# A software pipeline's first batch runs one iteration sooner, with two new stage orders

## The chip, the cores and the metric

The kernel runs on one core of a Trainium2 chip. The core has a matrix engine (TensorE, PE in the profile; its weight loads are PEld), a vector engine (VectorE, DVE), an activation engine (ScalarE, ACT), a general one (GpSimd, POOL) and a queue that here only starts transfers (SyncE, SP). Each executes its own instructions strictly in order and waits on semaphores for the others. The metric is device time of one execution in microseconds (us).

## The reference

Input x is (4, 2048, 256), four batches of 2048 tokens. Four layers follow, each added to the residual after a layer norm:

```
x = x + ln(softmax_attention(ln(x)))            # 16 heads of 16, q and k scaled per head
x = x + ln(channel_mix(ln(x)))                  # r = sigmoid(xr Wr), k = relu(xk Wk)^2, r * (k Wv)
x = x + ln(linear_attention_block(ln(x)))       # 8 heads, elu+1 features, then h = gelu(.. w1 + b1) w2 + b2
x = x + ln(silu(x Wg) * (x Wu)) Wd ..           # weights are integers / 127
```

The linear attention sums k v over all tokens of a batch, so its second half (from the message on) can begin only when the first half has seen a whole batch.

## The kernel before

**Two programs.** `softmax_attention` computes the first layer, and in its gaps the front part of the later layers for the first batch (four chunks of 512 tokens, `EARLY = 4`). Then `later_layers` does all the rest for 16 chunks (`NC`), of which chunks 0 to 3 already have their front part in DRAM. The change touches only the order in `later_layers`.

**Streams.** The stages of a chunk are grouped into eight streams (`STAGES`, L1106), and stream s treats chunk `it - SHIFT[s]` in iteration `it` (L1104): a software pipeline of 21 iterations, 0 to 20.

- `0`: load the attention result, add, normalise (`in0`, `in1`, `in2`, L1644 to L1660), keep a copy (`keep_x1`, L1564).
- `1`: turn the tokens (`mix`, L1356, L1505, L1662), the products r, k, val (L1361 to L1380), `f`, `x2`, `n2`, `u` on VectorE (L1679 to L1712).
- `2`: turn u, products k, v, q with exponentials (L1382 to L1406, L1715 to L1731), the sum `kv` (L1408, L1733).
- `l`: `load_msg` on SP (L1241), `diag` on VectorE, which spreads the batch's sums into a block matrix (L1739).
- `m`: message matmul `msg` (L1417, L1749), `y`, `yT` (L1768, L1427, L1540).
- `a`, the GELU network: `load_x2`, `b2` on POOL (L1289), `fc0`, `fc1` (L1432, L1545), `proj0` to `proj3` (L1443), and on VectorE `o` (L1779), the residual and its statistics.
- `b`, the gated network: `x4`, `n4` (L1786, L1795), `nT` (L1449), `n4_low`, six `up` (L1454, L1574, L1804) with `high` and `low` halves, four `down` (L1471).
- `c`: `ffn` statistics and `out` (L1823, L1830).

Streams 0, 1, 2 run chunks 4 to 15 only (`FIRST_CHUNK`), in iterations 0 to 11, 1 to 12, 2 to 13. Streams l, m, a, b, c run all 16 chunks, from iterations 1, 2, 3, 4 and 5 on.

**Orders.** What each engine does within an iteration is written out by hand in `PE_ORDER`, `ACT_ORDER` and `DVE_ORDER` (L1113 to L1127); POOL follows VectorE's order, SP one order for all (L1128). `phase_of` (L1143) chooses which: `thin` while only 0, 1, 2, l, m run, `all` as long as one of 0, 1, 2 runs beside later streams, `drain` after that. `run` (L1150) executes the stages of the streams that are there; `loops` (L1137) cuts the iterations into stretches with the same streams. A stretch of one iteration is straight code, a longer one a hardware loop; the full iterations 6 to 11 are such a loop.

**Shared banks.** TensorE's results go to eight banks, used by many stages in turn: 0 and 1 for all turned tiles and q, 2 and 3 and 4 and 5 for r, k, val, v, messages, gates and down, 6 and 7 for fc and proj. `free_01`, `free_23` and so on (L1330 to L1354) wait until the last reader of a bank is through. `mix` on TensorE, for instance, waits for `n1_done` and for the last q's `q_done`; `mix_r` waits for `ffn_read`, given by `out`.

**Tail.** Iteration 18 is the last with the GELU network (chunk 15), beside the gated network of chunk 14; iteration 19 has the gated network of chunk 15 alone, iteration 20 its `ffn` and `out`. In the `drain` order of VectorE, `o` stands behind all `up` and `low`.

Of the kernel before, what the change touches and what calls it, by code (L numbers as in the profile page):

```python
# [52 lines left out]
NC = B * T // N  # L53
# [25 lines left out]
EARLY = 4  # L79
# [89 lines left out]
def softmax_attention(nc, x_in, rot, ent, floats, ints, rows, weight_mem, row_mem, narrow, ident, heads_out, W, x2_dram, n2_dram, q_dram, kv_sums, layer_sem):  # L169
# [932 lines left out]


SHIFT = {"0": -EARLY, "1": 1 - EARLY, "2": 2 - EARLY, "l": LEAD, "m": LEAD + 1, "a": LEAD + 2, "b": LEAD + 3, "c": LEAD + 4}  # L1104
FIRST_CHUNK = {stream: EARLY if stream in "012" else 0 for stream in SHIFT}
STAGES = {"0": "load_in in0 in1 in2 keep_x1", "1": "mix mix_r mix_k val f x2 n2 u", "2": "uT k k_low k_feat v q q_low q_feat kv", "l": "load_msg diag", "m": "msg y yT",  # L1106
          "a": "load_x2 b2 fc0 fc1 proj0 proj1 proj2 proj3 o",
# [2 lines left out]
STREAM = {stage: stream for stream, stages in STAGES.items() for stage in stages.split()}  # L1110
# [3 lines left out]
    "fill": "mix uT k mix_r q mix_k val v kv".split(),  # L1114
    "all": "fc0 mix fc1 uT mix_k mix_r nT val up0 up1 proj0 up2 up3 proj1 msg proj2 up4 up5 proj3 v k down0 yT down1 down2 q kv down3".split(),
    "thin": "msg mix uT q v mix_k mix_r val k kv yT".split(),
    "drain": "fc0 fc1 nT proj0 up0 up1 proj1 up2 up3 proj2 msg proj3 up4 up5 down0 yT down1 down2 down3".split()}
ACT_ORDER = {
    "fill": "mix uT k mix_r mix_k q v keep_x1".split(),
    "all": "fc0 mix fc1 uT mix_k mix_r nT keep up0 up1 high0 high1 up2 up3 high2 high3 up4 up5 high4 high5 v k yT q keep_x1".split(),  # L1120
    "thin": "mix uT v mix_k mix_r q k keep_x1 yT".split(),
    "drain": "fc0 fc1 keep nT up0 up1 high0 high1 up2 up3 high2 high3 up4 up5 high4 high5 yT".split()}
DVE_ORDER = {
    "fill": "mix k_low in0 k_feat q_low in1 q_feat f in2 x2 kv n2 u".split(),
    "all": "ffn x4 b2 mix out n4 in0 n4_low f up0 up1 low0 low1 x2 up2 up3 low2 low3 msg n2 up4 up5 low4 low5 u y k_low o k_feat in1 q_low in2 q_feat kv diag".split(),
    "thin": "msg mix y in0 q_low in1 f q_feat x2 k_low n2 k_feat in2 u kv diag".split(),
    "drain": "x4 b2 ffn n4 out n4_low up0 up1 low0 low1 up2 up3 low2 low3 msg up4 up5 low4 low5 y o diag".split()}  # L1127
SP_ORDER = dict.fromkeys(PE_ORDER, "load_in load_msg load_x2 x2 n2 q_feat out".split())  # L1128

# [4 lines left out]
    (2 * KC, "mix_step")) for name in names.split()]  # L1134


def loops():  # L1137

    cuts = sorted({shift + n for s, shift in SHIFT.items() for n in (FIRST_CHUNK[s], FIRST_CHUNK[s] + 1, NC)})
    return [(a, b, [s for s, shift in SHIFT.items() if shift + FIRST_CHUNK[s] <= a < shift + NC]) for a, b in zip(cuts, cuts[1:])]  # L1140


def phase_of(streams):  # L1143
    first, last = set("012"), set("lmabc")
    if "0" in streams and set("012lm") >= set(streams):
        return "thin"
    return "drain" if first.isdisjoint(streams) else "fill" if last.isdisjoint(streams) else "all"


def run(eng, orders, stages):  # L1150


    def once(it, first, streams):
        phase = phase_of(streams)
        place = {stage: i for i, stage in enumerate(PE_ORDER[phase])}

        def counter(here):
            def chunks_past(there):
                shift = SHIFT[STREAM[there]]
                if first < shift + FIRST_CHUNK[STREAM[there]]:  # L1160
                    return FIRST_CHUNK[STREAM[there]]
                if first >= shift + NC:
                    return NC
                return it - shift + chunks_past.before(there)
            chunks_past.before = lambda there: place.get(there, -1) < place.get(here, -1)
            return chunks_past

        for stage in orders[phase]:
            if stage in stages and STREAM[stage] in streams:
                stages[stage](it - SHIFT[STREAM[stage]], counter(stage))  # L1170

    for first, end, streams in loops():
        if end - first == 1:
            once(first, first, streams)
        else:
            with eng.Fori(first, end) as it:
                once(it, first, streams)
# [737 lines left out]
```

## Time and profile before

| | us |
|---|---|
| median of 3 runs (3211.13 to 3213.09) | 3212.5 |
| the profiled execution's own time | 3212.55 |
| its span in the profile | 3210.7 |
| TensorE busy / ScalarE busy / VectorE busy | 2925.7 / 2332.2 / 1481.2 |
| mean granted clock of TensorE, share of full speed | 0.982 |
| first program | to about 2012 |
| later layers, iterations 0 to 20 | from about 2012 to the end |

Times in the trace count from the span's start. The page has one line for each engine, and the costliest groups of instructions with their line in the kernel, count, busy time and mean duration. In a timeline, equal instructions that follow each other are merged into one row with their count, and a number in brackets is the engine's idle time before the row, with what ended it. TensorE's clock is granted at 2.4 GHz (1.00) or 1.2 GHz (0.5); the column PEclk is its mean over a stretch. Matmuls overlap, so that their busy times may add up to a little more than their distance.

### The profile page before, as it was taken

The page shows a single profiled execution, that of the slowest core. Times are in us where ns is not written, and L with a number is a line of the kernel's source. Part 1 is how long each engine was busy: PE and PEld are TensorE (multiplying, and loading weights), DVE is VectorE, ACT ScalarE, POOL GpSimd, SP SyncE. Part 2 cuts the span into 40 slices and gives each one's busy share as a digit, 9 for nine tenths or more (in the row PEclk, how much of TensorE's full clock was granted, in tenths as well). Part 3 has the DMA queues.
Part 4 walks back from the last instruction along what each step waited for, and adds up shares of the span by engine and source line. Part 5 has one row for each costly group of instructions (what it writes and reads, how often), then busy time and mean ns, then how long its engine had stood idle before and what let it go on. Part 6 is the DMA issues. An engine that isn't in the chain of part 4 may idle for free. (4 is left out here: it accounts for less than half of the span.)

```text
span 3210.7 us, 48004 instructions
## 1 busy us (share of the span) xinstructions
PE 2925.7 (91%) x18048; PEld 1172.8 (37%) x18048; DVE 1481.2 (46%) x3536; ACT 2332.2 (73%) x2586; POOL 214.9 (7%) x193
## 2 busy tenths in 40 slices
PE   1998998999999999999999999489999999999986
PEld 0221221222222222222222222266666666666654
DVE  6221220322441333232421311668888888866574
ACT  2999999999999999999999999223343334333332
POOL 0000000000000000000000000111111111111110
PEclk9999999999999999999999999699999999999998
DMA  3411111311211221111210110221122111111010
GB/s 115 141 41 36 59 39 36 101 37 35 89 37 35 83 68 42 57 42 43 69 55 28 45 42 21 81 66 53 53 78 66 59 59 59 46 56 50 26 47 21
DMA packets 125601, 177.69 MB, mean 55 GB/s; under 512 B 42248, under 2 KB 100616, under 8 KB 125128
## 3 DMA queue, kind: packets, MB, share of 16 engines
q1 hardware_dynamic: 122392, 172.53, 16.7%
q8 instruction: 140, 2.29, 0.3%
q10 hardware_dynamic: 2992, 2.23, 0.2%
q14 instruction: 77, 0.63, 0.1%
HBM read 107.62 MB, written 67.11 MB: 54 GB/s over the span
## 5 line engine op out<-in xcount | busy, mean ns | idle before, releaser
L717 ACT ACTIVATE probs<-ps 128x1024 f32<-128x1024 f32 x2048 | 1894.4, 1173 | 87.0 <-PE ps L456 83.6
L585 PE MATMUL ps<-probs,vals 128*32 128x512 f32 x8192 | 1094.2, 607 | 0.0
L456 PE MATMUL ps<-qT,kT 64*128 64x512 f16 x4096 | 730.3, 387 | 109.8 <-DMA kT<-split_dram 28.1
L456 PEld LDWEIGHTS ps<-qT,kT 64*128 64x128 f16 x4096 | 173.5, 93 | 1152.0 <-ACT probs L717 1025.3
L872 DVE COPY sums<-ps 128x512 f32<-128x512 f32 x64 | 44.3, 692 | 502.3 <-PE ps L585 502.3
L585 PEld LDWEIGHTS ps<-probs,vals 128*32 128x32 f32 x8192 | 162.0, 108 | 294.2 <-issue 232.8
L1310 PE MATMUL layers_ps<-yT,weight_mem 128*128 128x512 f32 x512 | 227.6, 595 | 11.2 <-ACT hT L1551 10.0
L1316 PE MATMUL layers_ps<-weight_mem,hT 128*128 128x256 f32 x1024 | 231.5, 380 | 0.0
L1578 ACT ACTIVATE gate<-layers_ps 128x512 f32<-128x512 f32 x96 | 57.3, 597 | 224.9 <-PE layers_ps L1464 224.8
L1316 PEld LDWEIGHTS layers_ps<-weight_mem,hT 128*128 128x128 f32 x1024 | 193.0, 190 | 29.8
L1464 PE MATMUL layers_ps<-n4T,weight_mem 128*128 128x512 f16 x768 | 176.7, 384 | 7.3 <-DVE n4T L1801 7.3
L1551 ACT ACTIVATE hT<-layers_ps,weight_mem 128x512 f32<-128x512 f32 x128 | 86.5, 686 | 112.5 <-PE layers_ps L1310 112.3
L1310 PEld LDWEIGHTS layers_ps<-yT,weight_mem 128*128 128x128 f32 x512 | 94.2, 190 | 126.1 <-issue 103.8
L791 DVE TENSOR_SCALAR qk<-ps,q_factor 128x512 f32<-128x512 f32 x32 | 24.0, 750 | 227.5 <-PE ps L447 227.3
L1464 PEld LDWEIGHTS layers_ps<-n4T,weight_mem 128*128 128x128 f16 x768 | 75.8, 99 | 96.8 <-DVE n4T L1801 7.7
L1480 PE MATMUL layers_ps<-weight_mem,gated 128*128 128x256 f16 x768 | 90.4, 273 | 14.0 <-DVE gated L1818 14.0
L1586 ACT ACTIVATE gated<-gate 128x512 f16<-128x512 f32 x96 | 59.0, 627 | 49.6 <-DVE gate L1811 49.5
L1811 DVE SCALAR_TENSOR_TENSOR gate<-layers_ps,gate 128x512 f32<-128x512 f32 x96 | 63.9, 689 | 63.6 <-PE layers_ps L1464 63.0
L1282 POOL TENSOR_TENSOR rstd_x<-ve_x,neghalf_k 128x4 f32<-128x4 f32 x56 | 61.3, 1095 | 470.8 <-DVE ve_x L1633 470.8
L1316 PE MATMUL layers_ps<-weight_mem,uT 128*128 128x256 f32 x384 | 85.1, 379 | 1.5 <-issue 1.5
L1480 PEld LDWEIGHTS layers_ps<-weight_mem,gated 128*128 128x128 f16 x768 | 74.6, 98 | 26.5 <-issue 8.7
L1627 DVE BATCH_NORM_STATS2 stats_x<-x 128x6 f32<-128x256 f32 x224 | 78.7, 414 | 1.9
(224 smaller groups left out, 2607.6 us busy)
## 6 DMA issues: line engine op xcount, KB each, us to landing
split_dram<-parts SPq DMA_DIRECT2D x28, 768.0 KB, 3.7
qT<-split_dram SPq DMA_DIRECT2D x126, 128.0 KB
kT<-split_dram SPq DMA_DIRECT2D x126, 128.0 KB
heads_dram<-result SPq DMA_DIRECT2D x64, 128.0 KB, 7.4
q_in<-q_dram SPq DMA_DIRECT2D x16, 512.0 KB, 3.3
n_in<-n_dram SPq DMA_DIRECT2D x16, 512.0 KB, 3.4
x_in<-x_dram SPq DMA_DIRECT2D x16, 512.0 KB, 5.2
out_dram<-y_out SPq DMA_DIRECT2D x16, 512.0 KB, 4.3
```

Of the source, the lines that this page charges most:

```text
L456: last = nc.tensor.matmul(SCORES[slot][:, n * BANK:(n + 1) * BANK], kT[buf][rows, j * P:(j + 1) * P], qT[buf][rows, q0:q0 + BANK], start=T ...
L585: mm = nc.tensor.matmul(ACC[32 * c:32 * c + 32, :], vals[buf][:, j, :], probs[:, j % PROBS, c * BANK:(c + 1) * BANK], start=(j == 0), stop ...
L717: nc.scalar.activation(probs[:, j % PROBS, half * T // 2:(half + 1) * T // 2], SCORES[slot_of(at)], ACT.Exp, scale=OPERAND_SCALE ** -2).th ...
L1282: pool.tensor_tensor(rstd[l][:, :], ve[l][:, :], neghalf[:, :], ALU.pow).then_inc(sem("rstd_" + l), 1)
L1310: last = nc.tensor.matmul(dst, w[:, k, i * P:(i + 1) * P], x[:, k, :], start=(k == 0), stop=(k == kk - 1))
L1316: last = nc.tensor.matmul(dst, x[:, k, blk * P:(blk + 1) * P], w[:, k, :], start=(k == 0), stop=(k == kk - 1))
L1464: last = nc.tensor.matmul(ps[:, a + i, :], W16[w][:, k, m * P:(m + 1) * P], n4T16[:, p, k, :], start=(p == k == 0), stop=(p == 1 and k == ...
L1480: last = nc.tensor.matmul(dst, gated16[:, p, k, blk * P:(blk + 1) * P], W16["wd"][:, k, :], start=(p == k == 0), stop=(p == 1 and k == M2 ...
L1551: A(hT[:, i, :], ps[:, 6 + i % 2, :], ACT.Gelu, bias=W["b1"][:, 0, i:i + 1]).then_inc(sem("gelu_done"), 1)
L1586: A(gated16[:, 0, m, :], gate[:, m % 2, :], ACT.Copy).then_inc(sem("gated_high"), 1)
L1627: ins = V.bn_stats(stats[l][:, k, :], src(k))
L1811: V.scalar_tensor_tensor(dst, ps[:, up_bank(m) + 1, :], DEQUANT / NORM_SCALE * HIDDEN_SCALE if exact16 else DEQUANT, gate[:, m % 2, :], AL ...
```

## The change

Streams l, m, a, b, c get two spans: chunks 0 to 3 (the first batch, whose front part exists beforehand) with a shift smaller by one, the others as before. Each of these streams then pauses for one iteration between chunk 3 and chunk 4: l in iteration 4, m in 5, a in 6, b in 7, c in 8. Two iterations get orders of their own: `no_gelu` (iteration 6) and `tail` (iteration 18). `loops` and the counter of finished chunks follow the spans. The iterations that change, with the chunk of each stream:

| iteration | before | after |
|---|---|---|
| 0 | 0(4) | 0(4) l(0) |
| 1 | 0 1 l(0) | 0 1 l(1) m(0) |
| 2 | 0 1 2 l(1) m(0) | 0 1 2 l(2) m(1) a(0) |
| 3 | 0 1 2 l m a(0) | 0 1 2 l m a(1) b(0) |
| 4 | 0 1 2 l m a b(0) | 0 1 2 m a b(1) c(0) |
| 5 | all streams | without m |
| 6 | all streams | without a, order `no_gelu` |
| 7 | all streams | without b |
| 8 | all streams | without c |
| 18 | a(15) b(14) c(13), order `drain` | the same, order `tail` |

Iterations 9 to 11 remain as a loop; 0 to 8 are straight code.

```
 SHIFT = {"0": -EARLY, "1": 1 - EARLY, "2": 2 - EARLY, "l": LEAD, "m": LEAD + 1, "a": LEAD + 2, "b": LEAD + 3, "c": LEAD + 4}
+SOONER = 1
...
 PE_ORDER:
+    "no_gelu": "mix uT q mix_k mix_r nT val up0 up1 up2 up3 msg up4 up5 v k down0 yT down1 down2 kv down3".split(),
+    "tail": "fc0 fc1 nT proj0 proj1 proj2 proj3 up0 up1 up2 up3 up4 up5 down0 down1 down2 down3".split(),
...
 ACT_ORDER:
+    "no_gelu": "mix uT q mix_k mix_r nT keep up0 up1 high0 high1 up2 up3 high2 high3 up4 up5 high4 high5 v k yT keep_x1".split(),
+    "tail": "fc0 fc1 keep nT up0 up1 high0 high1 up2 up3 high2 high3 up4 up5 high4 high5".split(),
...
 DVE_ORDER:
+    "no_gelu": "mix q_low ffn q_feat out x4 n4 in0 n4_low f up0 up1 low0 low1 x2 up2 up3 low2 low3 msg n2 up4 up5 low4 low5 u y k_low in1 k_feat in2 kv diag".split(),
+    "tail": "x4 b2 ffn n4 out n4_low o up0 up1 low0 low1 up2 up3 low2 low3 up4 up5 low4 low5".split(),
...
+def spans(stream):
+    if stream in "012":
+        return [(EARLY, NC, SHIFT[stream])]
+    return [(0, EARLY, SHIFT[stream] - SOONER), (EARLY, NC, SHIFT[stream])]
...
 def phase_of(streams):
     first, last = set("012"), set("lmabc")
     if "0" in streams and set("012lm") >= set(streams):
         return "thin"
+    if "0" in streams and "b" in streams and "a" not in streams:
+        return "no_gelu"
+    if set("abc") == set(streams):
+        return "tail"
     return "drain" if first.isdisjoint(streams) else "fill" if last.isdisjoint(streams) else "all"
...
-                stages[stage](it - SHIFT[STREAM[stage]], counter(stage))
+                stages[stage](it - streams[STREAM[stage]], counter(stage))
```

## Rows read from the trace of the kernel before

**Rows 1.** The page: engines, and the groups of fc (L1310) and proj (L1316).
```profile
PE 2925.7 (91%) x18048; PEld 1172.8 (37%) x18048; DVE 1481.2 (46%) x3536; ACT 2332.2 (73%) x2586; POOL 214.9 (7%) x193
...
L1310 PE MATMUL layers_ps<-yT,weight_mem 128*128 128x512 f32 x512 | 227.6, 595 | 11.2 <-ACT hT L1551 10.0
L1316 PE MATMUL layers_ps<-weight_mem,hT 128*128 128x256 f32 x1024 | 231.5, 380 | 0.0
```

**Rows 2.** Windows, one per iteration (2 to 6, 8): length, busy of each engine, clock.
```profile
2069.69:2117.37 47.68, 33.81 (x137) 26.21 (x137) 40.17 (x103) 10.14 (x10) 8.47 (x7) 0.81 0.28 82
2117.37:2179.65 62.28, 57.80 (x232) 40.41 (x233) 39.48 (x116) 16.10 (x18) 7.09 (x7) 0.95 0.12 43
2179.65:2251.80 72.15, 71.40 (x338) 49.64 (x337) 58.93 (x153) 28.52 (x35) 10.63 (x10) 1.00 0.20 59
2251.80:2325.10 73.30, 71.45 (x338) 49.62 (x337) 63.77 (x167) 28.52 (x35) 12.28 (x11) 1.00 0.20 58
2325.10:2398.79 73.69, 71.45 (x339) 49.65 (x337) 64.14 (x167) 28.47 (x35) 12.06 (x11) 1.00 0.22 65
...
2473.25:2547.66 74.41, 71.45 (x339) 49.63 (x337) 64.32 (x167) 28.48 (x35) 12.18 (x11) 1.00 0.21 63
```

**Rows 3.** VectorE's timeline in iteration 6: lag, slowed pair, the four waits, `o`.
```profile
2329.40 0.16 DVE L1746 COPY kv_diag<-kv_sums 32x2 f32<-32x2 f32 x1
...
2338.41 3.38 DVE L1674 SCALAR_TENSOR_TENSOR xk<-n1T,weight_mem,xk 128x512 f32<-128x512 f32 x2
...
2352.45 1.23 DVE L1801 SCALAR_TENSOR_TENSOR n4T<-layers_ps,n4T 128x1024 f16<-128x1024 f32 x1 [2.49 <-ACT n4T L1559]
2354.77 1.22 DVE L1682 SCALAR_TENSOR_TENSOR r_gate<-r_gate,layers_ps 128x1024 f32<-128x1024 f32 x1 [1.09 <-PE layers_ps L1316]
...
2370.39 0.17 DVE L1755 TENSOR_SCALAR denom<-layers_ps 128x16 f32<-128x16 f32 x1 [1.92 <-PE layers_ps L1424]
...
2387.74 1.23 DVE L1718 TENSOR_SCALAR k_feat<-layers_ps 128x1024 f32<-128x1024 f32 x1 [0.83 <-PE layers_ps L1316]
2388.89 1.22 DVE L1782 TENSOR_TENSOR o<-layers_ps,o 128x1024 f32<-128x1024 f32 x1
...
2392.19 1.22 DVE L1722 SCALAR_TENSOR_TENSOR k_feat<-layers_ps,k_feat 128x1024 f32<-128x1024 f32 x1
```

**Rows 4.** Timeline of iterations 1 and 2: the first mix, the first message.
```profile
2034.05 0.88 DVE L1670 TENSOR_SCALAR xk<-n1T,one_minus_mu 128x512 f32<-128x512 f32 x2 [3.13 <-ACT n1T L1508]
...
2069.69 3.86 PE L1424 MATMUL layers_ps<-kv_diag,q_in 128*128 128x132 f32 x16 [17.93 <-DVE kv_diag L1746]
...
2073.59 0.17 DVE L1755 TENSOR_SCALAR denom<-layers_ps 128x16 f32<-128x16 f32 x1 [4.00 <-PE layers_ps L1424]
...
2079.71 0.88 DVE L1670 TENSOR_SCALAR xk<-n1T,one_minus_mu 128x512 f32<-128x512 f32 x2 [0.28 <-issue]
```

**Rows 5.** Timeline of TensorE: the same forms at either clock, and idle time before.
```profile
2086.87 3.60 PE L1310 MATMUL layers_ps<-xk,weight_mem 128*128 128x512 f32 x8
...
2168.54 1.09 PE L1304 MATMUL layers_ps<-ident,y 128*128 128x128 f32 x8 [1.89 <-DVE y L1776]
2171.82 6.21 PE L1310 MATMUL layers_ps<-uT,weight_mem 128*128 128x512 f32 x8 [2.19 <-issue]
...
2866.60 5.20 PE L1464 MATMUL layers_ps<-n4T,weight_mem 128*128 128x512 f16 x16 [2.38 <-DVE n4T L1801]
...
2950.15 3.62 PE L1464 MATMUL layers_ps<-n4T,weight_mem 128*128 128x512 f16 x16
2956.19 1.47 PE L1480 MATMUL layers_ps<-weight_mem,gated 128*128 128x256 f16 x12 [2.43 <-DVE gated L1818]
2959.30 1.09 PE L1304 MATMUL layers_ps<-ident,y 128*128 128x128 f32 x8 [1.64 <-DVE y L1776]
```

**Rows 6.** Timeline of iteration 19: `x4`, then `nT` of chunk 15.
```profile
3165.23 1.38 DVE L1638 TENSOR_SCALAR x<-o,mv_o,rstd_o 128x256 f32<-128x256 f32 x4 [1.19 <-POOL rstd_o L1282]
...
3173.45 1.97 PE L1304 MATMUL layers_ps<-ident,n 128*128 128x128 f32 x8 [7.25 <-DVE n L1638]
```

More of the change, by code:

```diff
@@ L1134 @@
     (2 * KC, "mix_step")) for name in names.split()]
+def spans(stream):
+    if stream in "012":
+        return [(EARLY, NC, SHIFT[stream])]
+    return [(0, EARLY, SHIFT[stream] - SOONER), (EARLY, NC, SHIFT[stream])]
 def loops():
-    cuts = sorted({shift + n for s, shift in SHIFT.items() for n in (FIRST_CHUNK[s], FIRST_CHUNK[s] + 1, NC)})
-    return [(a, b, [s for s, shift in SHIFT.items() if shift + FIRST_CHUNK[s] <= a < shift + NC]) for a, b in zip(cuts, cuts[1:])]
+    cuts = set()
+    for s in SHIFT:
+        for first, end, shift in spans(s):
+            cuts |= {shift + first, shift + end}
+        first, _, shift = spans(s)[0]
+        cuts.add(shift + first + 1)
+    cuts = sorted(cuts)
+    return [(a, b, {s: shift for s in SHIFT for first, end, shift in spans(s) if shift + first <= a < shift + end}) for a, b in zip(cuts, cuts[1:])]
 def phase_of(streams):
@@ L1158, in chunks_past @@
             def chunks_past(there):
[L1159 to L1164, printed above, removed]
+                s = STREAM[there]
+                if s in streams:
+                    n = it - streams[s]
+                    return n + chunks_past.before(there)
+                return max([FIRST_CHUNK[s]] + [end for _, end, shift in spans(s) if shift + end <= first])
             chunks_past.before = lambda there: place.get(there, -1) < place.get(here, -1)
```

## The prediction

> **What bounds the kernel now.** I read the page first: TensorE is busy 2925.7 of 3210.7 us, VectorE 1481.2 [rows 1]. That is an average over two programs, so I next cut the later layers, where the change lies, into their loop iterations, one window from the first matmul of the GELU network to the next (iteration 2: from its first message matmul) [rows 2]. The reader should compare two columns. From iteration 4 on TensorE is busy 71.4 of 72.2 to 74.4 us, but VectorE is busy 64 of the same 74: two engines are nearly full, and the time creeps from 73.30 to 74.41 while TensorE's work stays at 71.45. Iterations 2 and 3 have holes: TensorE works 33.8 of 47.7 and 57.8 of 62.3 us, at a mean clock of 0.81 and 0.95. The change fills such holes and opens others, so everything hangs on how long the thinned iterations become.
>
> **VectorE's real load.** "Busy" leaves out the small steps between dependent instructions. In iteration 6 (73.69 us) VectorE waited for others only four times, 2.49 + 1.09 + 1.92 + 0.83 = 6.33 us, and lost 3.38 - 1.42 = 1.96 us on one pair of multiply-adds that normally takes 1.42 and coincides with the b2 addition on POOL [rows 3]. So its own work is 73.69 - 6.33 - 1.96 = 65.4 us. Of this the GELU stream has only `o`, from 2388.89 to 2392.19, 3.3 us. An iteration without the GELU network therefore still holds 62.1 us of VectorE work, although TensorE loses 28.7 of its 71.45 us (227.6 / 16 for fc plus 231.5 / 16 for proj) [rows 1]. This is the main number of the forecast.
>
> **The change, part by part.** No work is added or removed: it is the same 16 chunks and 21 iterations. Streams l, m, a, b, c of chunks 0 to 3 move one iteration up; iterations 4 to 8 each lose one of them.
>
> *Iterations 0 and 1.* `diag` of chunk 0 now follows `in2` on VectorE, which was free at 2034.05 - 3.13 = 2030.92 [rows 4]; with 1.1 us it ends at 2032.0. TensorE's msg comes first in the thin order, 3.86 us at the low clock, so until 2035.9; VectorE's msg takes 2079.71 - 2073.59 = 6.1 us, so its mix of chunk 4 starts at 2042.0 instead of 2034.05: 8 us later, and the chain behind it (r, k, val, f, x2) too. `y` (3.4 us) is hidden in VectorE's wait for val. But TensorE's next iteration no longer waits for that chain's end: it starts with fc0, which needs only yT of chunk 0. ScalarE copies that behind keep_x1, which waits for x2; with the 8 us that makes 2069.2, against 2069.69 before: -0.5 us.
>
> *Iteration 2* gets the streams 0, 1, 2, l, m, a, exactly those of iteration 3 before, so 62.28 us. It begins after 8 us without matmuls, where iteration 3 began at full clock; a drop costs 1.6 us (16 matmuls 5.20 against 3.62) to 2.6 (8 wide ones 6.21 against 3.60) [rows 5]; I add 2.0. *Iteration 3* equals the old iteration 4 (72.15), *iteration 4* the old 5 (73.30) [rows 2].
>
> *Iteration 5* lacks m: msg (3.86 at half clock, 1.9 at full [rows 4]) and yT (1.09 [rows 5]) leave TensorE, so 73.30 - 3.0 = 70.3. VectorE loses 9 us, but in front of k_low, where it waits for TensorE anyway.
>
> *Iteration 6*, without a. VectorE enters it late: before, diag ends at 2329.56, 4.5 us after the boundary [rows 3]; without yT the boundary comes 0.9 sooner, 5.4. Until now fc0 covered this lag. The new order starts with mix, which waits for n1 and for banks that q_feat still reads: TensorE idles about 3.8 us. From there VectorE sets the pace: 5.4 lag + 62.1 work + waits. The waits, by the order: 0.6 for the copied n1T; 1.3 for q (uT, its copy and q take 5.9 us after n1T, VectorE's mix 4.7); 1.2 for x4's rstd from POOL, as in the 1.19 before x4 [rows 6]; 1.4 for val, which the order puts behind nT, which needs n4; 0.8 for msg, which needs all gate banks read; 0.9 for kv: 6.2. TensorE ends 0.4 before VectorE: 5.4 + 62.1 + 6.2 - 0.4 = 73.3 us at full clock. TensorE then has gaps of some 4 us before mix, before nT (n4 late) and before msg. The trace has a drop after 1.89 + 2.19 us of idleness, and none after 2.43 + 1.64 [rows 5], so below nothing to three drops. I take three, since these gaps are single and longer: q and val 1.6 each, msg 1.9 (3.86 against half of it): 78.4 us. Bounds: 62.1, if lag and waits vanish; 82, if each drop costs 2.6 and one more falls on kv.
>
> The Trainium skill, "TensorE: Matmul & The Clock Gate" (Part 1, HAM oscillation), says that waits between bursts of matmuls put the clock back to half, again at each recurrence; it speaks against this change. By that rule the three drops are paid in full (78.4); by the drain iterations' rows alone none would be (73.3).
>
> *Iteration 7*, without b, is the old iteration 3 with ffn and out in VectorE's wait for val: 62.28; without its late drop (6.21 instead of 3.6) 59.7. *Iteration 8*, without c, is the old iteration 4: 72.15.
>
> *Behind it* the iterations 9 and 10 stand where 5 and 6 stood, with less lag: 2 x 74.41 - 73.30 - 73.69 = 1.8 us less [rows 2].
>
> *Tail order.* Four proj in a row put `o` (3.3 us) before the gates' reads instead of behind them. Gates and down then end 0.7 us later, but x4 of the last chunk starts at 3161.5 instead of 3165.23 [rows 6]; ffn, which stands before n4, now waits for down (until 3167.0), so nT starts at 3170.6 instead of 3173.45: -2.9 us. Its wait of 7.25 before becomes 3.6, so I leave the low clock there as it is.
>
> *Queues.* The moved loads (three of 512 KB a chunk) are issued by SP one iteration sooner, behind the same waits as in the old iteration 3; stores queued behind load_msg are due later than msg. POOL's b2 addition moves to where VectorE idles. Both at nothing, with 0 to 2 us if a store is held up. The longer straight code replaces three turns of the loop: nothing either, since straight iterations are no slower than looped ones [rows 2].
>
> **Sum.** Old iterations 2 to 8: 2547.66 - 2069.69 = 477.97 us. New: 62.28 + 2.0 + 72.15 + 73.30 + 70.3 + 78.4 + 62.28 + 72.15 = 492.9, so +14.9; with -0.5, -1.8 and -2.9 it is +9.7. The profiled execution took 3212.55 (span 3210.7), the median is 3212.5: 3222.2 us. Break-even lies at 68.7 us for iteration 6. A measurement here can tell some 0.2%, 6.4 us, from no change: 3206.1 to 3218.9.
>
> **Rivals.**
> *The clock holds.* The gaps of iterations 6 and 7 cost no drops, as in the drain: 5.1 and 2.6 us less, 3214.5, no difference. For it: the 2.43 + 1.64 row; against: the 1.89 + 2.19 row.
> *VectorE loses its lag.* In iteration 6 the lag of 5.4 and all waits are absorbed, leaving the 62.1 of work: 16.3 us less, 3205.9, faster. It decides from 62.3 us for iteration 6 down. For it: q_low, ffn and q_feat stand before x4 in the order, so there is work to fill waits with. Against: VectorE executes in order and mix cannot start before q_feat has read its banks.
> *TensorE bounds it.* Iteration 6 falls to TensorE's 71.45 - 28.7 plus the 1.9 it idles now, 44.6 us: 33.8 less, 3188.4, much faster. Against: 62.1 us of VectorE work don't fit. The Trainium skill, "Perfetto Trace Analysis" (Identifying the Most-Contended Engine), would have one look at the engine with the highest occupancy, here TensorE, which leads to this rival.
> That the orders aren't used is excluded: iteration 6 alone has streams 0 and b without a, iteration 18 alone a, b, c.
>
> **How the numbers follow.** The forecast 0.61, with 3216 to 3230 as its own range (iteration 6 from 73 to 82, iteration 2's drop 0 to 2.6); the clock holds 0.27; the lag lost 0.08; TensorE bounds it 0.03; some 0.01 for anything worse. The range from 3207 to 3230 leaves out the two fast rivals and the worst tail. Slower by over 0.2%: most of the forecast's case, 0.59; within: 0.30; faster: 0.11.
>
> **What would show it.** Right: iteration 6 (the one stretch with gates but without GELU activations) takes 73 to 82 us with TensorE busy about 45 to 50 and VectorE over 58; the clock there is under 1.00; iteration 2 close to 64; nT of the last chunk 2 to 3 us sooner against the end of proj. Wrong: iteration 6 under 68.7 us, or a start of iteration 2 away from 2069 by several us.

## The result, and the profile after

The changed kernel takes 3222.12 us (median of 9 runs, 3219.67 to 3223.72), the one before on the same chip 3212.6 (9 runs): a ratio of 1.0032, 95% interval [1.0024, 1.0041]. It is 0.32% slower, a little over the 0.2% that the prediction took as the least that can be told from no change. The forecast was 3222.2 us.

The profiled execution of after took 3221.08 us (span 3219.3), that of before 3212.55 (3210.7). The engines on the page of after, against [rows 1]:

```profile
PE 2938.5 (91%) x18048; PEld 1178.0 (37%) x18048; DVE 1478.0 (46%) x3536; ACT 2334.2 (73%) x2587; POOL 214.3 (7%) x193
```

The counts of matmuls and of VectorE's instructions are the same, so no work came or went. TensorE is busy 12.8 us longer with the same matmuls, as a lower clock would make it. Where, the windows show. These are iterations 2 to 8 of after, each from the first fc matmul to the next (5 ends with its last `down`, as 6 has no fc); columns: length, then busy time (and number of instructions) of TensorE, weight load, VectorE, ScalarE, POOL, then the granted clock and the DMA's busy share and GB/s. They answer to [rows 2].

```profile
2066.66:2130.47 63.81, 59.73 (x233) 41.25 (x233) 46.20 (x132) 16.22 (x18) 10.74 (x9) 0.93 0.22 67
2130.47:2203.44 72.97, 71.39 (x338) 49.64 (x337) 59.77 (x153) 28.53 (x35) 11.43 (x10) 1.00 0.19 58
2203.44:2276.73 73.29, 71.45 (x338) 49.65 (x337) 63.76 (x167) 28.54 (x35) 12.29 (x11) 1.00 0.15 44
2276.73:2346.23 69.50, 68.64 (x314) 46.86 (x312) 53.33 (x132) 27.54 (x34) 10.35 (x9) 1.00 0.21 69
2346.23:2428.85 82.62, 57.76 (x243) 38.70 (x242) 64.01 (x170) 24.00 (x28) 9.31 (x9) 0.79 0.26 77
2428.85:2491.48 62.63, 58.16 (x234) 40.46 (x233) 43.85 (x125) 16.30 (x19) 10.64 (x9) 0.95 0.13 43
2491.48:2563.28 71.80, 71.40 (x339) 49.66 (x338) 58.64 (x152) 28.35 (x35) 10.56 (x9) 1.00 0.23 67
```

One line stands out. Iteration 6 lacks 28.7 of some 71 us of TensorE's work, takes 82.62 us, and its clock is 0.79. VectorE's 64.01 us are as many as in iteration 4, though it has no `o`: it enters the iteration with work of the one before, as the first of these two rows shows (the last copy of `diag` of iteration 5, and that of iteration 6).

```profile
2351.42 0.16 DVE L1769 COPY kv_diag<-kv_sums 32x2 f32<-32x2 f32 x1
...
2428.98 0.16 DVE L1769 COPY kv_diag<-kv_sums 32x2 f32<-32x2 f32 x1
```

The next question is what VectorE waits for there. Its waits in iteration 6 of after (waiting instruction, releaser, us in total, times, longest):

```profile
DVE q L1750 <- PE layers_ps L1333: 5.5, 1, 5.5
DVE denom L1778 <- PE layers_ps L1447: 3.3, 1, 3.3
DVE kv_sums L1759 <- PE layers_ps L1436: 2.4, 1, 2.4
DVE xk L1693 <- ACT n1T L1531: 1.8, 1, 1.8
DVE n L1661 <- POOL rstd_x L1305: 1.2, 1, 1.2
DVE r_gate L1705 <- PE layers_ps L1339: 1.2, 1, 1.2
DVE gate L1834 <- PE layers_ps L1487: 0.6, 1, 0.6
DVE n4T L1824 <- ACT n4T L1582: 0.2, 1, 0.2
```

Together 16.0 us (16.04 from the unrounded idle times of the timeline). The length less the waits is 82.62 - 16.04 = 66.6 us, the number to keep for the experiments. It is VectorE's own line, its busy time and the small steps between: that the two add up to the length is so by the way they are counted, and no proof by itself. What the experiments can show is which of the two parts a change acts on. Of the rows, xk waits for the copied n1T, n for x4's rstd, r_gate for val, denom for msg; none waits for a transfer. The three longest waits are for TensorE, and TensorE's timeline of the same stretch shows why (idle time before a row in brackets):

```profile
2350.31 1.94 PE L1327 MATMUL layers_ps<-ident,n 128*128 128x128 f32 x8 [3.92 <-DVE q L1754]
...
2356.77 6.73 PE L1333 MATMUL layers_ps<-uT,weight_mem 128*128 128x512 f32 x8 [1.42 <-ACT uT L1548]
...
2370.07 5.23 PE L1339 MATMUL layers_ps<-weight_mem,xr 128*128 128x256 f32 x16 [3.13 <-DVE y_out L1661]
2378.54 1.10 PE L1327 MATMUL layers_ps<-ident,n 128*128 128x128 f32 x8 [3.24 <-DVE n L1661]
2379.47 3.62 PE L1339 MATMUL layers_ps<-weight_mem,k_act 128*128 128x256 f32 x16
...
2395.83 3.86 PE L1447 MATMUL layers_ps<-kv_diag,q_in 128*128 128x132 f32 x16 [4.82 <-DVE gate L1834]
2402.35 6.05 PE L1487 MATMUL layers_ps<-n4T,weight_mem 128*128 128x512 f16 x16 [2.66 <-issue]
...
2424.02 3.47 PE L1436 MATMUL layers_ps<-v_ones,k_feat 128*128 128x130 f32 x16 [3.53 <-issue]
```

The eight wide matmuls of q took 6.73 us, against 3.60 at full clock [rows 5]; the granted clock in their stretch is 0.54, so they ran at the 1.2 GHz level for nearly their whole length, in place of 2.4 GHz. `mix` (1.94 for 1.09), part of mix_r (5.23 for 3.62), msg (3.86), the `up4` behind it (6.05 for 3.62) and kv (3.47) ran low too; `val` (3.62), though 3.24 us of idleness stand ahead of nT, did not.

The start of the second program and the tail. VectorE's mix and TensorE's timeline of after, iteration 1 and the first matmul of iteration 2, against [rows 4]:

```profile
2040.00 0.88 DVE L1693 TENSOR_SCALAR xk<-n1T,one_minus_mu 128x512 f32<-128x512 f32 x2
...
2044.50 5.87 PE L1333 MATMUL layers_ps<-xk,weight_mem 128*128 128x512 f32 x8 [8.84 <-DVE xr L1697]
...
2066.66 6.31 PE L1333 MATMUL layers_ps<-yT,weight_mem 128*128 128x512 f32 x7 [8.51 <-ACT yT L1566]
```

And TensorE in iterations 18 and 19 of after, against [rows 6]:

```profile
3146.06 14.08 PE L1339 MATMUL layers_ps<-weight_mem,hT 128*128 128x256 f32 x64
...
3182.75 1.97 PE L1327 MATMUL layers_ps<-ident,n 128*128 128x128 f32 x8 [3.56 <-DVE n L1661]
```

All four `proj` run in one piece (64 matmuls), and the wait ahead of the last nT is 3.56 us where it was 7.25.

**Where the time went.** The first program ended 1.76 us sooner in the profiled execution of after (VectorE clears `n1T` at 2012.29, before at 2014.05), so lengths are compared, not times. From there to iteration 2: 54.37 us, before 55.64 (-1.27). Iterations 2 to 8: 2563.28 - 2066.66 = 496.62 us, before 477.97 (+18.65). Iterations 9 to 12: 73.69, 73.91, 73.89 and 73.48, together 294.97, before 298.64 (-3.67). About half of that is one slow turn of the old loop, iteration 10:

```profile
2622.07:2698.16 76.09, 73.14 (x338) 50.23 (x337) 64.31 (x167) 28.48 (x35) 12.16 (x11) 0.98 0.20 62
```

TensorE is busy 73.14 us there, where its neighbours have 71.45 with the same matmuls. Iterations 13 to 17: the same. From the start of iteration 18 to the end: 88.6, before 91.94 (-3.35). With the -1.76 these make +8.6, the difference of the spans. The second program by itself is 10.36 us longer. The -1.76 is chance: in the thirteen traces kept, the first program, which is the same in all, ends between 2009.57 and 2014.41 us.

### The profile page after: what moved, and what is told of

Read it like the earlier page. It is cut to its first block and busy times, and to the rows that moved or that the text cites. A ratio compares the mean times of both kernels' runs of the same rounds, so it can differ in the third digit from the quotient of the medians.

```text
span 3219.3 us, 47638 instructions
## 1 busy us (share of the span) xinstructions
PE 2938.5 (91%) x18048; PEld 1178.0 (37%) x18048; DVE 1478.0 (46%) x3536; ACT 2334.2 (73%) x2587; POOL 214.3 (7%) x193
## 5 line engine op out<-in xcount | busy, mean ns | idle before, releaser
L1561 ACT ACTIVATE q<-q 128x1024 f32<-128x1024 f32 x12 | 12.7, 1057 | 96.8 <-DVE q L1750 96.8
```

## The experiments

The theory: iteration 6 runs at VectorE's pace, its own work plus its waits, and the waits are longer than they must be because gaps of TensorE bring down its clock. Rivals: VectorE is not what limits it, but TensorE's chain at the low clock; or the special order itself is at fault; or the loss lies elsewhere (ramp, tail). Each kernel ran beside the kernel before on the same chip; a ratio is to that.

### The tail order alone, and all but the tail order

The kernel before with the rows `"tail"` of the three orders and their two lines in `phase_of`:

```
     if "0" in streams and set("012lm") >= set(streams):
         return "thin"
+    if set("abc") == set(streams):
+        return "tail"
```

> The kernel before with the new order for iteration 18 alone. If the tail order gives what the prediction's tail step says, 2.9 us less than before: about 3209.7 us, with nT of the last chunk 1 to 3 us sooner after the last proj and its wait near 3.6 instead of 7.25 us. If ffn and down simply take the place of o, no difference (3212.6).

Measured: 3208.27 us (11 runs) against 3212.84, ratio 0.9988 [0.9979, 0.9997].

The changed kernel without these two lines, so that iteration 18 has the old `drain` order:

> The changed kernel with the old order for iteration 18, so the earlier start and the no_gelu order alone. If the parts add up, 3 us above the changed kernel: about 3225 us. If the tail order's gain hangs on the rest, the two kernels are equal (3222).

Measured: 3225.05 us (5 runs), ratio 1.0038 [1.0024, 1.0051].

What follows: by the medians the tail order brings 4.6 us by itself and 2.9 us (3225.05 - 3222.12) inside the change, but the first interval leaves 1 to 7 us open, and the second pair can't be told apart by its runs (1.0038 [1.0024, 1.0051] and 1.0032 [1.0024, 1.0041]). The traces are sharper: from the start of iteration 18 to the end it is 91.94 us before and 91.6 in the changed kernel without the two lines, against 89.2 with the tail order alone and 88.6 in the change, so 2.7 and 3.0 us, in one execution each. It is a small gain of its own, and everything else in the change costs some 12 us (3225.05 against 3212.84).

### Iteration 6 in the general order

```
-    if "0" in streams and "b" in streams and "a" not in streams:
-        return "no_gelu"
```

> The changed kernel with the general order in iteration 6 instead of its own. My theory: VectorE sets that iteration whatever the order, and the own order spends its first microseconds waiting (for mix and for q); the general order lets VectorE do ffn and x4 there, so iteration 6 takes 74 to 80 us instead of 82.6 and the total 3215 to 3220. Rival: the own order is needed, because q comes last in the general one; then iteration 6 takes 85 us or more and the total is above 3224.

Measured: 3214.73 us (10 runs), ratio 1.0008 [0.9998, 1.0017]; iteration 6 took 74.57 us, near the lower end of the theory's 74 to 80. VectorE's waits in that iteration:

```profile
DVE n4T L1822 <- ACT n4T L1580: 4.8, 1, 4.8
DVE denom L1776 <- PE layers_ps L1445: 3.3, 1, 3.3
DVE r_gate L1703 <- PE layers_ps L1337: 1.1, 1, 1.1
...
```

What follows: the order written for this iteration is 7.4 us worse than the order it replaces (3222.12 against 3214.73). The wait of 5.5 us for q is gone, since q stands at the end, where VectorE has other work. The clock of the iteration is 0.79 as before, so the low clock alone does not make 82 us.

### A quarter of VectorE's block work in iteration 6

In the norms' statistics and applications, u and y, for that one iteration, VectorE does one block of 128 tokens and leaves out the other three:

```
-                for k in range(K4):
+                for k in range(1 if LEAN[0] else K4):
```

> The changed kernel where, in iteration 6 alone, VectorE treats one of the four blocks of 128 tokens in its norm statistics, norm applications, u and y (the other three blocks are left out). That takes about 19 us of VectorE work away and leaves TensorE's work, the waits and every semaphore as they are. My theory, VectorE bounds iteration 6: it falls from 82.6 to 64 to 69 us and the total to about 3205 to 3209. Rival, TensorE at its low clock bounds it: iteration 6 stays above 78 us and the total above 3217.

Measured: 3210.78 us (10 runs), ratio 0.9995 [0.9985, 1.0004]; iteration 6 took 70.49 us. Neither forecast held: it fell well below the 78 us of the rival, but not to 64 to 69. VectorE is busy 46.47 us in it (64.01 after). Two of its waits there:

```profile
DVE gate L1836 <- PE layers_ps L1489: 3.3, 3, 2.2
...
DVE k_feat L1743 <- PE layers_ps L1341: 2.2, 1, 2.2
```

What follows: VectorE's work is on the path, since 17.5 us less of it gave 12.1; but it is not the whole path. 5.4 us came back as waits, most of it for TensorE in these two rows, which were 0.6 and nothing in the change. TensorE, at a clock of 0.81 there, is next in line, close behind.

### The clock held in iteration 6

Matmuls without use (fp16, 128x512, into a bank that `proj` left free) ahead of mix, mix_r, nT, msg, up4 and kv:

```
-    "no_gelu": "mix uT q mix_k mix_r nT val up0 up1 up2 up3 msg up4 up5 v k down0 yT down1 down2 kv down3".split(),
+    "no_gelu": "warm0 mix uT q mix_k warm1 mix_r warm2 nT val up0 up1 up2 up3 warm3 msg warm4 up4 up5 v k down0 yT down1 down2 warm5 kv down3".split(),
...
+            WARM = {"warm0": 15, "warm1": 10, "warm2": 16, "warm3": 16, "warm4": 6, "warm5": 10}
```

> The changed kernel with idle matmuls (their result is never read) in iteration 6, ahead of mix, r, nT, msg, up4 and kv, where TensorE waits, so that its clock stays up; the work, the order and VectorE are as in the changed kernel. My theory: the low clock makes VectorE wait longer for q and msg and delays val, u and kv, worth 5 to 8 us: iteration 6 takes 74 to 78 us instead of 82.6, the total 3214 to 3218, and the rest of it is VectorE's. Rival, the clock alone makes iteration 6 long: it falls under 68 us. Rival, the clock is off the path: it stays at 82 us or gets longer.

Measured: 3215.8 us (10 runs), ratio 1.0011 [1.0002, 1.002]; iteration 6 took 74.67 us, inside the theory's 74 to 78. Its window, then VectorE's waits:

```profile
2347.06:2421.73 74.67, 62.91 (x316) 39.42 (x313) 63.77 (x169) 24.07 (x28) 9.31 (x9) 0.98 0.28 85
```

```profile
DVE q L1759 <- PE layers_ps L1333: 1.5, 1, 1.5
DVE denom L1787 <- PE layers_ps L1447: 1.4, 1, 1.4
DVE n L1670 <- POOL rstd_x L1305: 1.2, 1, 1.2
DVE r_gate L1714 <- PE layers_ps L1339: 1.2, 1, 1.2
DVE k_feat L1750 <- PE layers_ps L1339: 1.0, 1, 1.0
DVE kv_sums L1768 <- PE layers_ps L1436: 0.9, 1, 0.9
DVE xk L1702 <- ACT n1T L1540: 0.9, 1, 0.9
...
```

What follows: with 73 matmuls more on TensorE the iteration is 7.95 us shorter, at a clock of 0.98 in place of 0.79 (q takes 3.67 us). The waits fall from 16.0 to 8.3 us, by 7.7; the length less the waits is 66.4 us, as in the change (66.6). This is the clearest reading of the study: the clock acts on what VectorE waits and leaves its own line as it is, while leaving out block work cut that line, and the length with it. The clock is not held everywhere: `v` and `k` took 8.83 us, 7.10 in the change, from which the 1.0 for k_feat comes; so 7.95 is what these idle matmuls gave back, not the whole price.

### VectorE's order in iteration 6

`ffn` and `x4` go first, and `out` ahead of q_feat, so that VectorE works while TensorE makes q:

```
-    "no_gelu": "mix q_low ffn q_feat out x4 n4 in0 n4_low f up0 up1 low0 low1 x2 up2 up3 low2 low3 msg n2 up4 up5 low4 low5 u y k_low in1 k_feat in2 kv diag".split(),
+    "no_gelu": "ffn x4 mix q_low out q_feat n4 in0 n4_low f up0 up1 low0 low1 x2 up2 up3 low2 low3 msg n2 up4 up5 low4 low5 u y k_low in1 k_feat in2 kv diag".split(),
```

> The changed kernel where VectorE's order in iteration 6 begins with ffn, x4, mix, q_low, out, q_feat, n4 instead of mix, q_low, ffn, q_feat, out, x4, n4; TensorE's and ScalarE's own orders stay, q near the front. If VectorE's first waits are what the own order loses, iteration 6 takes 71 to 75 us, as with the general order (74.6) or a little less, and the total is 3211 to 3216. If TensorE's order is at fault, it stays above 80 us.

Measured: 3213.21 us (10 runs), ratio 1.0001 [0.9991, 1.001]; iteration 6 took 72.84 us, both as forecast. VectorE's waits in it:

```profile
DVE denom L1778 <- PE layers_ps L1447: 3.0, 1, 3.0
DVE kv_sums L1759 <- PE layers_ps L1436: 2.5, 1, 2.5
DVE r_gate L1705 <- PE layers_ps L1339: 1.1, 1, 1.1
DVE n4T L1824 <- ACT n4T L1582: 0.3, 1, 0.3
```

6.9 us of waits, 72.84 - 6.9 = 65.9 again. Moving three names in one order returns 8.9 us of the kernel's time (3222.12 - 3213.21), nearly the whole loss. q still runs below full clock (5.06 us), but nobody waits for it.

### The order and the held clock together

The edits of the two runs above in one kernel:

```
 PE_ORDER:
+    "no_gelu": "warm0 mix uT q mix_k warm1 mix_r warm2 nT val up0 up1 up2 up3 warm3 msg warm4 up4 up5 v k down0 yT down1 down2 warm5 kv down3".split(),
 DVE_ORDER:
+    "no_gelu": "ffn x4 mix q_low out q_feat n4 in0 n4_low f up0 up1 low0 low1 x2 up2 up3 low2 low3 msg n2 up4 up5 low4 low5 u y k_low in1 k_feat in2 kv diag".split(),
```

> The changed kernel with VectorE's new order for iteration 6 and with the idle matmuls that hold the clock there, both at once (iteration 6 took 82.6 us in the changed kernel, 72.8 with the order alone, 74.7 with the idle matmuls alone). Theory: two different losses, the lower clock on TensorE's own stretches and the waits between the engines, so they add in part; what is left is VectorE's own work of 62 to 64 us and the waits at the ends: iteration 6 takes 66 to 70 us and the kernel 3207 to 3211 us. Rival: both remove the same waits of VectorE for TensorE; then iteration 6 takes 71.5 to 74 us and the kernel 3212 to 3215 us.

Measured: 3217.81 us (11 runs), ratio 1.0015 [1.0006, 1.0024]; iteration 6 took 76.44 us. Neither forecast held: with both cures the iteration is longer than with either. The first of VectorE's waits, and TensorE ahead of nT, tell why:

```profile
DVE n4T L1833 <- ACT n4T L1591: 5.9, 1, 5.9
...
2372.13 3.62 PE L1514 MATMUL layers_ps<-weight_mem 128*128 128x512 f16 x16
2375.58 1.04 PE L1327 MATMUL layers_ps<-ident,n 128*128 128x128 f32 x8
```

With x4 early, VectorE has n4 done at 2369.80 us and nT no longer waits for it, so the useless matmuls placed ahead of mix_r and nT fill no gap but stand in nT's way: it begins at 2375.58. All waits are 10.5 us, and 76.44 - 10.5 = 65.9, VectorE's own line as in the run with that order alone. Idle matmuls sized to the new order's gaps were not tried.

### Own orders for iterations 1 and 2

The start of iteration 2 waited for x2 of chunk 4, through ScalarE's line: `keep_x1` of chunk 5, which may not overwrite the copy that this x2 reads, stands there ahead of `yT`, and in after it waited 9.75 us for x2. Here mix of chunk 4 goes ahead of msg, and `keep_x1` moves into iteration 2:

```
 PE_ORDER:
+    "second": "mix msg mix_k mix_r val yT".split(),
+    "third": "fc0 fc1 mix proj0 uT proj1 mix_k mix_r val proj2 msg proj3 v k q kv yT".split(),
 ACT_ORDER:
+    "second": "mix mix_k mix_r yT".split(),
+    "third": "fc0 fc1 mix keep_prev uT mix_k mix_r v k q yT keep_x1".split(),
 DVE_ORDER:
+    "second": "mix msg y in0 f in1 x2 in2 n2 u diag".split(),
+    "third": "b2 mix in0 in1 f msg x2 k_low n2 k_feat y q_low o in2 q_feat u kv diag".split(),
```

> The changed kernel with own orders for iterations 1 and 2: mix ahead of msg in iteration 1, the copy of x1 moved behind the GELUs of iteration 2, so that yT no longer waits for x2, and fc0, fc1, proj0 ahead of what needs the chain of chunk 4 and 5. My theory of the ramp: TensorE's 8.8 and 8.5 us of idle time in iteration 1 come from VectorE's msg ahead of mix and from that copy; then iteration 3 begins 10 to 17 us sooner and the total is 3204 to 3213. Rival: the chain of chunk 5 sets the end of iteration 2 in any case; then iteration 3 begins at most 4 us sooner and the total stays above 3217.

Measured: 3217.23 us (11 runs), ratio 1.0018 [1.0009, 1.0027]. From VectorE's first clearing of the second program (2014.41 there, 2012.29 in the change) iteration 2 began after 42.79 us instead of 54.37, 11.6 sooner; but it took 69.84 us where it took 63.81, so that iteration 3 began only 5.5 us sooner: neither the theory's 10 to 17 nor the rival's 4 at most. The end of iteration 2 on TensorE:

```profile
2109.11 3.60 PE L1343 MATMUL layers_ps<-uT,weight_mem 128*128 128x512 f32 x8
2114.05 2.02 PE L1446 MATMUL layers_ps<-v_ones,k_feat 128*128 128x130 f32 x16 [1.34 <-DVE k_feat L1755]
2123.99 1.94 PE L1337 MATMUL layers_ps<-ident,y 128*128 128x128 f32 x8 [7.92 <-DVE q L1764]
2127.04 9.14 PE L1343 MATMUL layers_ps<-yT,weight_mem 128*128 128x512 f32 x14 [1.11 <-ACT yT L1576]
```

What follows: y was there at 2117.0, but its turning waited 7.92 us for the banks that q_feat still read. Half of the earlier start, 6.0 us, was given back in the same iteration.

With the new VectorE order of iteration 6 as well:

```
 DVE_ORDER:
+    "no_gelu": "ffn x4 mix q_low out q_feat n4 in0 n4_low f up0 up1 low0 low1 x2 up2 up3 low2 low3 msg n2 up4 up5 low4 low5 u y k_low in1 k_feat in2 kv diag".split(),
```

> Both order changes (iteration 6's VectorE order, iterations 1 and 2). If the two losses are independent, their gains add up to 17 to 25 us: 3196 to 3205, faster than both kernels of the case. If what the ramp gains is given back in iteration 6 (VectorE's lag), under 12 us is left of it and the total stays above 3210.

Measured: 3207.61 us (11 runs), ratio 0.9985 [0.9976, 0.9994]. That is 14.5 us below the changed kernel, between the two forecasts. The gains do add up (3222.12 less 3217.23 and less 3213.21 makes 4.9 + 8.9 = 13.8); the first was smaller than I had counted on.

Then yT ahead of q in iteration 2, on TensorE and (not shown) in ScalarE's order, with VectorE's y ahead of n2 and k_low:

```
-    "third": "fc0 fc1 mix proj0 uT proj1 mix_k mix_r val proj2 msg proj3 v k q kv yT".split(),
+    "third": "fc0 fc1 mix proj0 uT proj1 mix_k mix_r val proj2 msg proj3 v k yT q kv".split(),
...
-    "third": "b2 mix in0 in1 f msg x2 k_low n2 k_feat y q_low o in2 q_feat u kv diag".split(),
+    "third": "b2 mix in0 f msg x2 y n2 u in1 k_low o k_feat in2 q_low q_feat kv diag".split(),
```

> The own orders for iterations 1 and 2 and VectorE's new order for iteration 6 (together 3207.6 us before this run), with one thing changed in iteration 2: yT of chunk 5 stands ahead of q on TensorE and ScalarE, and y ahead of n2 and k_low on VectorE, so that yT no longer waits for q_feat to free its banks. Theory: the gain of the earlier start was given back in the wait of 7.92 us ahead of yT and in the slow fc0 behind it (9.99 against some 6.3 us); without them iteration 3 starts 8 to 11 us sooner than there, at 2116 to 2119 us in the trace, and the kernel takes 3196 to 3200 us. Rival: the end of iteration 2 is set by the whole chain of VectorE (mix, f, msg, x2, y one after the other), which no order of TensorE shortens; then iteration 3 starts within 2.5 us of where it did (2127 us) and the kernel takes 3205 to 3210 us.

Measured: 3212.95 us (11 runs), ratio 1.0 [0.9991, 1.0009]. A miss: iteration 3 began at 2130.78, later than both forecasts. yT was ready to move at 2112.1, but ScalarE's line had the exponential of k ahead of it, and that waited for k_low on VectorE, which I had put behind u and in1. Hence one more order of VectorE:

```
+    "third": "b2 mix in0 f msg x2 k_low y k_feat n2 in1 u q_low o q_feat in2 kv diag".split(),
```

> As the run before with yT ahead of q, but in iteration 2 VectorE does k_low and k_feat early (mix, f, msg, x2, k_low, y, k_feat, and n2, in1, u, q_low behind them). There ScalarE had yT ready to move at 2112.2 us and moved it at 2122.8, because it stood in line behind the exponential of k, which waited until 2120.6 for VectorE's k_low. Theory: that line was all; yT moves at 2113 to 2115 us, q and kv_sums follow at once, and iteration 3 starts at 2119 to 2123 us (2130.8 there, 2125.9 with the two orders that gave 3207.6 us); the kernel takes 3201 to 3206 us. Rival: what VectorE then still owes of chunk 6's first stages (in1, in2, diag, o) is late in iteration 3 in place of it, and the sum of iterations 2 and 3, 143.6 us there with yT after q and 147.9 with yT first, stays at 141 to 146 us; then 3205 to 3211 us.

Measured: 3206.28 us (11 runs), ratio 0.9985 [0.9975, 0.9994]. Iteration 3 began at 2125.18, not at the 2119 to 2123 of the theory, and iterations 2 and 3 took 69.65 + 72.72 = 142.4 us: the rival's condition, and so is the time. Counted from the first clearing of the second program, iteration 3 even began no sooner than with yT behind q (112.33 us, there 111.99). In TensorE's waits from iteration 2 to the first fc of iteration 3 the longest is the one for y:

```profile
PE layers_ps L1337 <- DVE y L1809: 4.7, 1, 4.7
PE layers_ps L1343 <- DVE o L1815: 1.4, 1, 1.4
```

What follows: with yT early, TensorE waits for y (4.7) and then fc0 waits for `o` (1.4), both VectorE's. VectorE's line set the end of iteration 2 in each of the orders tried. Both versions, 3207.61 and 3206.28, beat the kernel before and the changed one, but not the kernel before with the tail order alone by anything that the runs can tell (0.9985 against 0.9988). The traces point to a gain: from the first clearing to the end they have 1192.20 and 1189.85 us, 1194.15 with the tail order alone, 1196.65 before; that is one execution each.

## Why the prediction was right

**The mechanism.** It rested on one reading: an iteration without the GELU network loses 28.7 us of TensorE's work and nearly none of VectorE's, and VectorE's pace then decides. The runs show it: less work on VectorE shortened the iteration (70.49 us), and more on TensorE, 73 matmuls, did not lengthen it (74.67). Lag, work and TensorE's lead made 5.4 + 62.1 - 0.4 = 67.1 us in the forecast. In after VectorE ends iteration 5's work 5.35 us behind the boundary, needs 61.5 for its own (77.56 from there to its end, less the waits), and ends 0.29 behind TensorE: 66.6.

**Iteration 6 was undersized by 4.2 us**, 82.62 against 78.4, just above its upper bound of 82. (That bound was added up wrongly: four drops of 2.6 on 73.3 make 83.7.) Most of the miss, 2.85 us, is the clock term; the rest, 1.37, stands at full clock, where I had 73.3 us with 6.2 of waits and the run with the held clock took 74.67 with 8.3. Term by term: n1T 0.6 forecast, 0.9 measured; q 1.3, 1.5; rstd 1.2, 1.2; val 1.4, 1.2; msg 0.8, 1.4; kv 0.9, 0.9; the 1.0 for k_feat was not in the list. So the list of waits was good. The clock term was 1.6 + 1.6 + 1.9 = 5.1 us and measured 7.95, from 82.62 to 74.67. By what each wait lost when the clock was held: q 4.0 (5.5 to 1.5), forecast 1.6; msg 1.9, as forecast; val nothing, forecast 1.6; and kv 1.5, n1T 0.9 and a gate 0.6, which I had left out; against these the 1.0 for k_feat came in. q paid most: its matmuls took 6.73 for 3.60, though the row 6.21 against 3.60 stood in [rows 5]; I had priced q by the 16 f16 matmuls of 5.20 against 3.62, and left out the slow turning of u ahead of it. One sign failed with it: TensorE is busy 57.76 us in iteration 6, not 45 to 50. Its work at full clock is 71.45 - 28.7 = 42.75, so the low clock cost it some 15 us, of which 7.95 at least reached the length. The drain iterations' rows, by which there would have been no drop, were the wrong neighbours. The rule of the Trainium skill that was weighed there, "TensorE: Matmul & The Clock Gate" (Part 1, HAM oscillation), a drop at each recurring wait, came nearer; the trace agrees with it at mix, mix_r, msg, up4 and kv, and not at nT and val.

**Iterations 2, 3, 4, 5, 7 and 8**: 64.3, 72.15, 73.30, 70.3, 62.28 and 72.15 forecast; 63.81, 72.97, 73.29, 69.50, 62.63 and 71.80 measured. Taking the length of an iteration from the old one with the same streams was right within 0.9 us each, and the sum within 0.5.

**The ramp**: 8 us of delay for the mix of chunk 4 were forecast, and 7.7 measured: it starts at 2040.00, 27.71 us after the first clearing, before at 2034.05 and 20.00 us after it. From the end of the first program to iteration 2: -0.5 forecast, -1.27 measured.

**Behind it**: -1.8 forecast, -3.67 measured over iterations 9 to 12. I counted two iterations with 74.41; that I did not count iteration 10 with its 76.09 is 1.7 of the 1.9 us between them. Why the new iterations have no such slow turn no run shows.

**The tail**: the wait ahead of nT 3.6 forecast, 3.56 measured; -2.9 forecast; by the two pairs of traces -2.7 and -3.0, and -3.35 between before and after.

So the total is right by the mechanism, and its closeness partly by balance: iteration 6 cost 4.2 us more than forecast, and the ramp, the iterations behind and the tail together gave 3.1 more (0.8 + 1.9 + 0.4), the other iterations 0.5. In the trace the second program is so 10.36 us longer, where +9.7 was forecast; the medians differ by 9.5. The break-even for iteration 6 comes out at about 72.3 us (82.62 less the 8.6 + 1.76 that the change loses), where I had 68.7: the run with 72.84 us came out even.

**The rivals.** That the clock holds was refuted: it is 0.79 in iteration 6. Held there by force, the kernel takes 3215.8 us, near the rival's 3214.5, but by balance: the rival took 5.1 us off iteration 6 and 2.6 off iteration 7, and 7.95 came off iteration 6 alone. TensorE as the bound is refuted by the same run, in which more work on TensorE goes with a shorter iteration; that rival had 44.6 us for it. The VectorE-loses-its-lag rival needed iteration 6 at 62.3 us, but the lag is there, 5.35 us, and even with a quarter of VectorE's block work the iteration took 70.49. What I had not thought of as a rival is that the special order would be worse than the general one: I took the order as given and listed its waits, but did not ask where the 5.5 us for q stood while `ffn`, `out` and `x4` were ready behind it.

What stays open: how short iteration 6 gets with idle matmuls fitted to the better order, and whether an order of iteration 2 exists in which y comes sooner.

## What to carry to other kernels

When a change thins an iteration on one engine, subtract its work on every engine and see which one keeps nearly all of it. Here that was VectorE, at 64 of 74 us, and moving streams sooner only opened holes on the other engine. An order for such an iteration is to put ready work of the bounding engine ahead of each instruction that waits; three names moved were worth 8.9 us here. And a step that starts sooner must be followed to the next place where its engines meet: of 11.6 us won ahead of iteration 2, 6.0 were lost again at its end.

## What the runs showed that was not expected

Matmuls whose result nobody reads shortened an iteration by 7.95 us (74.67 against 82.62, clock 0.98 against 0.79), because another engine waited for the slow ones.

The gaps do not all act alike: after idle times of 3.92, 3.13, 4.82 and 3.53 us ahead of mix, mix_r, msg and kv the next matmuls ran wholly or in part at the 1.2 GHz level, while after 3.24 us ahead of nT the following val ran at 2.4 GHz (3.62 us). Nor does the same gap in the same code act alike each time. In four turns of the old loop, iterations 8 to 11, the eight matmuls of mix_k came after 1.96, 1.97, 1.96 and 1.98 us of idleness and took 3.69, 3.70, 5.39 and 3.70 us; and in the tail of the run with VectorE's new order 48 `down` matmuls took 7.08 us after a gap of 2.24, in after 5.41 after 2.25. So a count of drops by the length of the gaps, as the prediction made it, is no more than an estimate.

And the same idle matmuls cost 3.6 us (76.44 against 72.84) under an order without the gap that they were made for.
